# First convolution in three fp32r products of split weights, and half of the weighted rows written by DVE in one operation each

## What was changed

The first convolution is done in three fp32r products as well, in a common form for both layers: ACT copies the high halves of its five weights, DVE subtracts the low halves into the place of the weights themselves, and `h1`, its transpose, the adjacencies (straight from PSUM) and the aggregate are split too. After the first two bases, the products go basis by basis. Relation rows of chunks 8 to 15 are written by DVE, compare and multiply in one operation; ACT keeps chunks 0 to 7. The ring of weighted rows shrinks from 10 to 6 chunks. For the last four chunks TensorE does the four first halves, then the four second halves. The last three weights of the second convolution load when parts of the first have been used. The diff, cut to its core:

```diff
-NORM_RING = 10
+NORM_RING = 6
+ACT_CHUNKS = 8
+GROUPED = 12
...
-        loop_w = (raw[2], raw[1])
...
+        w0 = [tile(f"w0_{k}", 2 + k) for k in range(BASES + 1)]
+        w0_lo = [tile(f"w0_lo{k}", 2 + k, F32R) for k in range(BASES + 1)]
+        w0_hi = [tile(f"w0_hi{k}", 7 + k, F32R) for k in range(BASES + 1)]
+        w1 = [tile(f"w1_{k}", k) for k in range(BASES + 1)]
+        w1_lo = [tile(f"w1_lo{k}", k, F32R) for k in range(BASES + 1)]
+        w1_hi = [tile(f"w1_hi{k}", slot, F32R) for k, slot in enumerate((12, 13, 7, 8, 9))]
...
 # sync
+            sp.wait_ge(S["kq_done"], 1)
+            sp.dma_start(w1[0][:], chunks(conv_d[5])).then_inc(ld_conv[5], 16)
             sp.wait_ge(S["v_done"], 1)
+            sp.dma_start(w1[1][:], chunks(conv_d[6])).then_inc(ld_conv[6], 16)
             sp.wait_ge(S["loop0_used"], 1)
+            sp.dma_start(w1[2][:], chunks(conv_d[7])).then_inc(ld_conv[7], 16)
+            sp.wait_ge(S["bases0_used"], 1)
+            for k in range(3, BASES + 1):
+                sp.dma_start(w1[k][:], chunks(conv_d[5 + k])).then_inc(ld_conv[5 + k], 16)
+            sp.wait_ge(S["bases0_used"], 2)
             sp.dma_start(w3[:], chunks(w3_d)).then_inc(ld_w3, 16)
...
 # ACT
+            def high_half(w, w_hi, landed, done, i):
+                act.wait_ge(landed, 16)
+                c = slice(2 * i, 2 * i + 2)
+                act.copy(flat(w_hi[:, c, :]), flat(w[:, c, :])).then_inc(done, 1)
...
-            for c in range(10, EC):
-                weighted(c)
...
+            for layer in range(2):
+                for k in range(3):
+                    if layer == 0:
+                        act.wait_ge(S["mix_done"], k + 1)
+                    else:
+                        act.wait_ge(S["adj_lo"], k + 1)
+                    act.copy(adj_of(adj_hl[:, layer, 0, :, :], k), mixed_of(k, BASES * layer, BASES)).then_inc(S["adj_hi"], 1)
+            for k in range(3):
+                act.wait_ge(S["adj_lo"], 3 + k + 1)
+                act.copy(adj_of(norm_cols[:].rearrange("p (b n) -> p b n", b=1), k), mixed_of(k, 2 * BASES, 1)).then_inc(S["norm_cols_ready"], 1)
+            for c in range(DC):
+                act.wait_ge(S["agg0_done"], c + 1)
+                act.copy(flat(g_hl[:, 0, c, :, :]), agg_banks[c][:]).then_inc(S["g0_hi"], 1)
...
 # DVE
+            def weighted_rows(c):
+                dve.wait_ge(S["t_used"], c - NORM_RING + 1)
+                for j in range(2):
+                    dve.tensor_scalar(type_n[:, c % NORM_RING, j, :], iota[:, 0:2 * P], keys[:, 2, c:c + 1], norm_hl[:, j, c:c + 1],
+                                      ALU.is_equal, ALU.mult).then_inc(S["type_n_rows_v"], 1)
+
+            def low_half(w, w_hi, w_lo, highs, done, k, i):
+                c = slice(2 * i, 2 * i + 2)
+                dve.wait_ge(highs, 2 * k + i + 1)
+                dve.tensor_tensor(flat(w_lo[:, c, :]), flat(w[:, c, :]), flat(w_hi[:, c, :]).bitcast(F32), ALU.subtract).then_inc(done, 1)
...
+            low0(0, 0)
+            low0(0, 1)
+            low0(1, 0)
+            weighted_rows(8)
...
 # PE
+            for c in range(GROUPED, EC):
+                last = type_half(c, 0)
+            last.then_inc(S["t_half"], 1)
+            for c in range(GROUPED, EC):
+                type_half(c, 1).then_inc(S["t_used"], 1)
...
-            for c in range(DC):
-                pe.matmul(agg_banks[c][:], h1[:, c * P:(c + 1) * P], adj[:, 0:BASES, :].rearrange("p b n -> p (b n)"),
-                          start=True, stop=True).then_inc(S["agg_done"], 1)
-            for c in range(DC):
-                pe.wait_ge(g_ready[c], 1)
-                for b in range(BASES):
-                    pe.wait_ge(ld_conv[1 + b], 16)
-                    last = pe.matmul(conv_acc[0][:], g_sb[:, c, b, :], base_w[0][b][:, c, :], start=False,
-                                     stop=(c == DC - 1 and b == BASES - 1))
...
+            def basis(layer, b, w_hi, w_lo, w_ready, k, stop):
+                acc = conv_acc[layer][:]
+                for c in range(DC):
+                    pe.wait_ge(S[w_ready], 2 * k + c // 2 + 1)
+                    pe.matmul(acc, g_hl[:, 0, c, b, :], w_hi[k][:, c, :], start=False, stop=False)
+                    pe.matmul(acc, g_hl[:, 0, c, b, :], w_lo[k][:, c, :], start=False, stop=False)
+                    last = pe.matmul(acc, g_hl[:, 1, c, b, :], w_hi[k][:, c, :], start=False, stop=(stop and c == DC - 1))
+                return last
+
+            aggregate(0, h1_hl, "h1_hi", "h1_lo", "agg0_done")
+            first_bases(0, "g0_hi", "g0_lo", w0_hi, w0_lo, "w0_lo", 1).then_inc(S["bases0_used"], 1)
...
+            basis(0, 2, w0_hi, w0_lo, "w0_lo", 3, False).then_inc(S["bases0_used"], 1)
...
+            basis(0, 3, w0_hi, w0_lo, "w0_lo", 4, True).then_inc(S["conv0_done"], 1)
```

More of the change, by code:

```diff
@@ L29 @@
 ONES_RING = 4
-NORM_RING = 10
+NORM_RING = 6
+ACT_CHUNKS = 8
+GROUPED = 12
 TILE = 8192
-PAIRS = 10 * TILE
+PAIRS = 12 * TILE
 TYPES = PAIRS + 4 * TILE
@@ L35 @@
 ONES = GATE_ROWS + EC * GATES * DSTM * 4
-ARENA = ONES + 10240
-MIX_BLKS = ((0, 1, 2), (3, 4, 5), (6, 7))
+IOTA = ONES + 4096
+KEYS = IOTA + 2048
+ARENA = KEYS + 4096
 NORM, W1, EK, EQ, IDXB, IDXM, S2, COMP, SMALLS = 0, 16, 32, 36, 40, 41, 42, 43, 51
@@ L77, in at, with tile @@
             return nc.alloc_sbuf_tensor_at(name, shape, dt, offset=base + offset)
-        raw = [at(f"raw{i}", [P, DC, D], F32, TILE * i) for i in range(10)]
+        def tile(name, slot, dt=F32):
+            return at(name, [P, DC, D], dt, TILE * slot)
+        wkq, wv = tile("wkq", 0), tile("wv", 1)
         pair_oh = at("pair_oh", [P, EC, D], F32R, PAIRS)
@@ L83, in gnn_stack @@
         type_oh = at("type_oh", [P, ONES_RING, 2 * P], F32, ONES)
[L84 to L94, removed]
-        loop_w = (raw[2], raw[1])
-        base_w = ((raw[3], raw[4], raw[5], raw[6]), (raw[7], raw[8], raw[9], raw[0]))
-        w1 = base_w[1] + (loop_w[1],)
-        w3 = raw[2]
+        iota = at("iota", [P, D], F32, IOTA)
+        eq_b = at("eq_b", [P, 2, 2, P], F32, KEYS)
+        kq_t = at("kq_t", [P, DC, P], F32, KEYS + 2048)
+        w0 = [tile(f"w0_{k}", 2 + k) for k in range(BASES + 1)]
[4 more added lines that the diff above has]
+        w1_hi = [tile(f"w1_hi{k}", slot, F32R) for k, slot in enumerate((12, 13, 7, 8, 9))]
+        w3 = tile("w3", 5)
+        g_hl = at("g_hl", [P, 2, DC, BASES, P], F32R, PAIRS + 2 * TILE)
+        adj_hl = at("adj_hl", [P, 2, 2, BASES, P], F32R, TYPES)
+        h2_hl = at("h2_hl", [P, 2, D], F32R, TYPES + 8192)
+        h1t_hl = at("h1t_hl", [P, 2, DC, P], F32R, GATE_ROWS)
+        h2t_hl = at("h2t_hl", [P, 2, DC, P], F32R, ONES)
+        h1_hl = at("h1_hl", [P, 2, D], F32R, KEYS)
         u_w = sb("u_w", [P, DC, RANK])
@@ L124, in gnn_stack @@
         h1 = sb("h1", [P, D])
-        r6 = sb("r6", [P, 4, D])
+        t_sb = sb("t_sb", [P, 2, D])
         x0 = r1
@@ L138, in gnn_stack @@
         x3 = x1
-        y_sb = r4
+        y_sb = squares = r4
         x4 = h1
@@ L190, in gnn_stack, with adj_of, mixed_of @@
         ld_w3 = sem("ld_w3")
-        g_ready = [sem(f"g_ready{c}") for c in range(DC)]
+        def adj_of(a, k):
+            if k == 2:
+                return a[:, :, 6 * DSTL:8 * DSTL].rearrange("p b (i m) -> p b i m", m=DSTL)
+            return a.rearrange("p b (n i m) -> p b n i m", i=2, m=DSTL)[:, :, 0:3, k, :]
+        def mixed_of(k, b0, n):
+            cols = mix_banks[k][:, 0:(3, 3, 2)[k] * MIXC]
+            return cols.rearrange("p (n b m) -> p b n m", b=2 * BASES + 1, m=DSTL)[:, b0:b0 + n]
         block = ctx.enter_context(nc.Block())
@@ L207, in _ @@
             sp.dma_start(bias_r[:], biases_d[0:3, :].rearrange("(o a) n -> o a n", o=1)).then_inc(S["ld_rows"], 16)
-            sp.dma_start(loop_w[0][:], chunks(conv_d[0])).then_inc(ld_conv[0], 16)
-            for b in range(BASES):
-                sp.dma_start(base_w[0][b][:], chunks(conv_d[1 + b])).then_inc(ld_conv[1 + b], 16)
+            for k in range(BASES + 1):
+                sp.dma_start(w0[k][:], chunks(conv_d[k])).then_inc(ld_conv[k], 16)
             sp.dma_start(u_w[:], chunks(u_d)).then_inc(S["ld_u"], 16)
@@ L298, in _ @@
             act.copy(flat(kq_t[:]), ps_x[:]).then_inc(S["kq_t_ready"], 1)
-            for c in range(3, 7):
-                weighted(c)
+            weighted(3)
+            high0(0, 0)
+            high0(0, 1)
+            weighted(4)
+            weighted(5)
+            high0(1, 0)
             act.wait_ge(S["g_done"], 1)
             act.copy(gates_sb[0:GATES * DSTM, :], ps_g[0:GATES * DSTM, :]).then_inc(S["g_taken"], 1)
+            high0(1, 1)
             act.wait_ge(S["s_done"], 1)
@@ L305, in _ @@
                      ps_s[:, 0:4 * GATES * DSTM].rearrange("p (n w m) -> p w n m", w=GATES, m=DSTM)).then_inc(S["s_taken"], 1)
-            weighted(7)
+            weighted(6)
             act.wait_ge(S["att_max"], 1)
@@ L309, in _ @@
```

(230 more changed lines are left out.)

37 lines of the change are left out of this document (17 added, 20 removed).

## What the kernel has to compute

```python
def _rel_graph_conv(h, src, dst, etypes, norm, basis, comp, bias, loop_w, apply_relu):
    hb = jnp.einsum('nd,bdo->bno', h, basis)          # 4 bases of 512x512
    coef = comp[etypes]                               # 8 relations
    m = coef[:, 0, None] * hb[0][src]
    for b in range(1, basis.shape[0]):
        m = m + coef[:, b, None] * hb[b][src]
    m = m * norm[:, None]
    agg = jax.ops.segment_sum(m, dst, num_segments=n)
    out = agg + bias + h @ loop_w
    if apply_relu:
        out = jax.nn.relu(out)
    return out
...
h = _rel_graph_conv(emb, src, dst, etypes, edge_norm, basis0, comp0, bias0, loop0, True)
h = _rel_graph_conv(h, src, dst, etypes, edge_norm, basis1, comp1, bias1, loop1, False)
```

## The kernel as it stood

| what | value |
|---|---|
| time, median of 3 (lowest to highest) | 99.3 us (99.02 to 99.46) |
| profiled execution: its own time, and its span | 98.97 us, 97.2 us |
| TensorE matmuls busy | 92.2 us (95%) |
| DVE busy | 46.5 us (48%) |
| ACT busy | 45.4 us (47%) |
| share of the chain that ended last: PE, DVE, ACT, DMA | 87%, 5%, 2%, 2% |
| granted TensorE clock | 1.0 |

### Its profile

One profiled execution on the slowest core, in us unless ns is written; L12 is line 12 of the kernel. 1 busy time (PEld: TensorE's weight loads), 2 busy tenths in 40 slices (PEclk: granted clock), 3 DMA queues, 4 the chain that ended last, 5 costly groups with the idle time before them and its releaser, 6 DMA issues.

```text
span 97.2 us, 1131 instructions
## 1 busy us (share of the span) xinstructions
PE 92.2 (95%) x384; PEld 60.3 (62%) x384; DVE 46.5 (48%) x122; ACT 45.4 (47%) x95; POOL 7.4 (8%) x24
## 2 busy tenths in 40 slices
PE   5988999999999999999999999999999999999980
PEld 4754479773548888584444444366888885757840
DVE  0999999108257110220296945935584005327031
ACT  6289253744594994221594495417280001516100
POOL 6773000000000000000000000050000000000000
DMA  1799999999999999200740000000000000000003
GB/s 19 247 336 341 407 387 388 389 388 347 266 367 388 390 384 387 111 0 7 271 161 0 0 0 0 0 0 0 0 0 0 0 0 0 7 0 0 0 0 108
DMA packets 8363, 14.81 MB, mean 152 GB/s; under 512 B 1123, under 2 KB 1379, under 8 KB 8358
## 3 DMA queue, kind: packets, MB, share of 16 engines
q1 hardware_dynamic: 8358, 14.74, 43.3%
HBM read 14.48 MB, written 0.26 MB: 152 GB/s over the span
## 4 chain that ended last, share of the span: by engine, by line
PE 87%; DVE 5%; ACT 2%; DMA 2%; issue 1%; DVEq 0%
PE ps_t L605 14%; PE ps_o L706 14%; PE ps_a L734 4%; PE ps_g L616 4%; PE ps_a L629 4%; PE ps_a L735 4%; PE ps_a L738 4%; PE ps_b L662 4%; PE ps_o L696 4%; PE ps_s L781 2%; PE ps_s L588 2%; PE ps_x L781 2%; PE ps_t L700 2%; DMA ints<-in_ints 2%; ACT L286 1%; PE ps_s L758 1%
## 5 line engine op out<-in xcount | busy, mean ns | idle before, releaser
L605 PE MATMUL ps_t<-pair_oh,type_n 128*128 128x512 f32 x64 | 16.8, 406 | 0.0
L278 ACT ACTIVATE type_n<-type_oh,norm_hl 128x256 fp32r<-128x256 f32 x32 | 13.5, 498 | 4.0 <-DVE type_oh L414 4.0
L706 PE MATMUL ps_o<-raw,r 128*128 128x512 f32 x32 | 14.2, 593 | 0.0
L605 PEld LDWEIGHTS ps_t<-pair_oh,type_n 128*128 128x128 f32 x64 | 11.7, 188 | 3.2 <-issue 0.8
L526 DVE TENSOR_TENSOR w_lo<-raw,w_hi 128x1024 fp32r<-128x1024 f32 x10 | 11.8, 1221 | 3.7 <-ACT w_hi L350 3.7
L706 PEld LDWEIGHTS ps_o<-raw,r 128*128 128x128 f32 x32 | 5.9, 191 | 7.1 <-issue 7.1
L350 ACT CAST w_hi<-raw 128x1024 fp32r<-128x1024 f32 x10 | 10.0, 1049 | 0.0
L414 DVE TENSOR_SCALAR type_oh<-iota,keys 128x256 f32<-128x256 f32 x16 | 5.4, 357 | 4.7 <-ACT type_n L278 4.7
L409 DVE TENSOR_SCALAR pair_oh<-iota,keys 128x512 fp32r<-128x512 f32 x16 | 6.7, 481 | 0.0
L734 PE MATMUL ps_a<-w_hi,g_hl 128*128 128x512 f32 x16 | 6.4, 403 | 0.0
L735 PE MATMUL ps_a<-w_lo,g_hl 128*128 128x512 f32 x16 | 6.3, 391 | 0.0
(11 more groups left out here) (249 smaller groups left out, 136.7 us busy)
## 6 DMA issues: line engine op xcount, KB each, us to landing
raw<-in_conv SPq DMA_DIRECT2D x10, 1024.0 KB, 13.9
raw<-in_wkq SPq DMA_DIRECT2D x2, 512.0 KB, 4.8
raw<-in_wv SPq DMA_DIRECT2D x1, 1024.0 KB, 8.0
raw<-in_w SPq DMA_DIRECT2D x1, 1024.0 KB, 5.1
r<-in_x SPq DMA_DIRECT2D x1, 256.0 KB, 2.7
bias<-in_biases SPq DMA_DIRECT2D x1, 256.0 KB, 9.4
out<-h SPq DMA_DIRECT2D x2, 128.0 KB, 1.7
u_w<-in_u SPq DMA_DIRECT2D x1, 128.0 KB, 13.6
```

Source lines behind the costliest of these rows:

```text
L278: act.activation(type_n[:, c % NORM_RING, j, :], type_oh[:, c % ONES_RING, :], ACT.Copy, scale=norm_hl[:, j, c:c + 1]).then_inc(S["type_n_ ...
L605: last = pe.matmul(ps_t[i][:], type_n[:, c % NORM_RING, j, i * P:(i + 1) * P], pair_oh[:, c, :], start=(c == 0 and j == 0), stop=(c == EC ...
L706: last = pe.matmul(conv_acc[0][:], g_sb[:, c, b, :], base_w[0][b][:, c, :], start=False, stop=(c == DC - 1 and b == BASES - 1))
```

## Forecast, written ahead of the run

TensorE was taken as the bound: 3.5 us saved in products and 0.7 us in aggregation make 4.2 us less, against about 0.4 us of stalls. Predicted time 95.3 us, range 94.5 to 97.0.

## Measured

Change in run time: -4.3%.

The changed kernel took 94.86 us (median of 4, 94.58 to 95.39) against 99.16 us (98.94 to 99.46) for the kernel before: a ratio of 0.9571, 95% interval 0.9533 to 0.9608, so 4.3 us less. The profiled execution took 95.39 us with a span of 93.6 us; it is the slowest of the four, and the one of before (98.97 us, span 97.2 us) was among the fastest of its kernel, so the two spans differ by less than the medians do. The difference stands at the front: the same stretch of weighted sums starts at 29.20 us before and at 30.12 us after; the chain after begins with a small load of 2.88 us, the one before with a load of 1.62 us.

What follows compares the result with a forecast made beforehand.

Steps and rivals of the forecast that it cites:

- TensorE bounds this stretch: From the first convolution's loop product to its last basis, waits run on TensorE without a gap; time is its instructions' sum.
- An fp32 product of 128x512 costs 0.86 us, three fp32r ones 0.68 us: First convolution: 20 loop and basis products save 0.175 us each, 3.5 us; aggregation falls from 3.4 to 2.75 us.
- The weighted rows' matmuls only change order: Weighted sums on TensorE: their matmuls are only reordered, and no saving is counted for them.
- The price falls on ACT and DVE, and fits: Ten high halves at 1.05 us, ten low at 1.22 us, plus splits; ACT loses about 8 us of rows to DVE.
- A stall of 0.4 us: First aggregate's high half queues behind the second layer's adjacency halves on ACT, costing about 0.4 us.
- The second convolution's last weights, loaded later: They load when the first convolution's bases are used and should land some 10 us before they are needed.
- The other side: In-order queues slip; ten late halves at 0.6 us each turn the gain into a loss, 100.5 us; slower 0.04.

## Afterwards

### Why the prediction was right, and where a size was off

The main cause of the measured 4.3 us is the cheaper arithmetic of the first convolution: with it put back to fp32, its splits left out and all else of the change kept, the kernel took 99.05 us instead of 94.86. In the profiles the first convolution, from the loop product to its last basis, shrank from 22.89 to 18.72 us, 4.17 us. Lines of the chain before, at the end of the first convolution and in the second:

```profile
62.77 1.05 PE ps_a L719 x2
...
66.79 0.49 PE ps_a L734
...
81.15 0.62 PE ps_b L751 x2
```

- *TensorE bounds this stretch, so its time is the sum of its instructions.* Right. The chain stays on TensorE through the whole stretch in both profiles. After the change TensorE was busy in all of its 18.72 us, at a granted clock of 1.0.
- *An fp32 product of 128x512 costs 0.86 us, three fp32r ones 0.68 us; 20 of them save 3.5 us, the aggregation 0.7 us.* Right term by term: the two loop parts fell from 1.72 to 1.37 us each (0.70 us), the bases with their small transpositions from 14.07 to 11.30 us (2.77 us; both together 3.47 us), the aggregation from 3.43 to 2.72 us (0.71 us). The mix between the loop parts kept its 1.96 us. The Trainium skill, page "FP8 and Floating Point Precision", section "Matmul Precision", states that true FP32 takes four passes through the array. The trace agrees in kind: 0.86 us is 3.8 times the 0.2275 us of an fp32r product.
- *The weighted rows' matmuls only change order and bring nothing by themselves.* Right. With only the DVE rows added to the kernel before, ACT was busy 6.3 us less and the time was 99.4 against 99.29 us, ratio 1.0012 (0.9985 to 1.0039).
- *The price falls on ACT and DVE, and fits.* Right in the main. The 8 us that ACT was to lose with its rows were 6.3 us, as instructions with a mean of 0.50 us overlap there (16 of them were 6.5 us of busy time). It fits, and the DVE rows are what makes it fit: with the split convolution kept but all weighted rows back on ACT the kernel took 97.93 us, 3 us of the gain gone, as TensorE waited for ACT's queue ahead of the first convolution's loop product. So neither half of the change can be priced alone: the rows are worth 0 without the split and 3 us with it.
- *A stall of 0.4 us where the aggregate's high half queues on ACT behind the second layer's adjacency halves.* This term was mis-sized; it is 0. The adjacency copies took 0.27 to 0.33 us each and the last of the small ones behind them ended at 45.78 us; ACT then waited 1.11 us for TensorE's first aggregate, so nothing queued. The prediction gave no rows for the 0.4 us. ACT after the change:

  ```profile
  45.59 0.19 ACT L380 COPY norm_cols<-ps_g 128x32 f32<-128x32 f32 x1
  46.88 1.08 ACT L383 CAST g_hl<-ps_t 128x512 fp32r<-128x512 f32 x2 [1.11 <-PE ps_t L792]
  ```
- *Left out of the sum:* 0.3 us in the second convolution, 18.38 us before and 18.08 after. It is there as well with the first convolution in fp32 (18.08 us), so it does not come from the first convolution's arithmetic, but from the rest of the change. The chains show where: before, the first basis product came right behind the aggregation and took 0.49 us instead of 0.23, as it began when ACT's first copy of the aggregate ended; after, the transposition of h2 (0.43 us) lies between, and that product took 0.23 us. These 0.26 us are most of the 0.3; that this move alone does it was not run.
- *The second convolution's last weights, loaded later, land some 10 us ahead.* Right: the two were issued from 53.68 us on and landed 5.6 and 7.9 us after their issue, by about 62 us. ACT's copies of them began at 64.62 us, TensorE's products with them at 72.16 us.
- *The other side, queues that slip until ten late halves of 0.6 us each give 100.5 us.* It did not come; its own terms, 99.3 less 4.2 and 6.0 more, add up to 101.1 us. At the end of the first convolution the margin was about 2 us. DVE ended a block of eight low halves at 59.07 us and then waited 1.17 us for ACT's high part of h2, and TensorE's first product that needs DVE's low part in place began at 61.69 us. With a third of the first convolution's basis matmuls left out, 3.65 us of TensorE's work, that margin was used up: TensorE stood idle for 1.52 us until DVE's block and the low part of h2 were done, and the kernel reached about 93.0 us at best, 1.8 us less. The last two of the eight halves belong to a weight that TensorE uses only at 69.44 us, yet the code puts them ahead of the low part of h2; a run with them behind it was not made.

The prediction's terms, 4.2 us less and 0.4 us more than the 99.3 us then known, add up to 95.5 us and not to the 95.3 us it named; that the slip went towards the measured 94.86 us is luck. The stall of 0.4 us that did not come and the 0.3 us that was left out take 95.5 to 94.8 us.

### What to carry to other kernels

Where the chain of waits stays on TensorE without a gap, price a change by matmuls at rates from the same trace: here three fp32r products for one fp32 product gained 21% of each, and the sum for the first convolution, 4.2 us, measured 4.17 us. Then check the helpers' order, not their busy share: at 54% busy ACT could not take back over 6 us of rows without 3 us of loss, since what TensorE needed next stood behind them in the queue. And look for the next bound before shaving further: the slack of DVE's queue at the end of the first convolution was about 2 us, and the next 3.65 us of matmuls were worth only half. That slack runs to the moment when TensorE needs DVE's result, not to the end of the stage before.

### What the runs showed of the hardware that was not expected

```profile
57.00:58.00 1.00, 0.44 (x2) 0.01 (x1) 1.00 (x2) 0.00 (x0) 0.00 (x0) 1.00 0.94 334
58.00:59.00 1.00, 0.04 (x1) 0.07 (x1) 1.00 (x3) 0.00 (x0) 0.11 (x1) 1.00 1.06 391
59.00:60.00 1.00, 1.00 (x3) 0.81 (x4) 0.14 (x1) 0.00 (x0) 1.00 (x2) 0.55 0.99 363
60.00:61.00 1.00, 1.00 (x4) 0.80 (x3) 0.32 (x1) 0.67 (x2) 0.31 (x1) 0.50 1.06 412
61.00:62.00 1.00, 1.00 (x4) 0.71 (x4) 0.84 (x2) 0.74 (x2) 0.00 (x0) 0.50 0.43 166
62.00:63.00 1.00, 1.00 (x7) 0.80 (x6) 0.84 (x2) 0.74 (x2) 0.00 (x0) 0.74 0.00 0
```

The eight aggregation products behind the wait took 3.62 us (58.96 to 62.58), seven of them 0.43 us each, where in the changed kernel they took 1.82 us (61.69 to 63.51) at 0.23 us each. This execution, of 94.49 us, was 1.5 us longer than the two (92.95 and 93.06 us) whose mean granted clock was 1.0. The Trainium skill, page "TensorE: Matmul & The Clock Gate", section "Part 1: The HAM clock gate", says that the throttled state is the default and that activity releases it. These rows agree: from 59 us on TensorE was busy throughout, and from 62.6 to 70 us the granted clock was 1.00 again. The two executions with a clock of 1.0 were not profiled, so how long TensorE waited in them is not shown.

A two-operation DVE instruction was little dearer than a one-operation one: 128x256, compare and multiply by a scalar of each partition into fp32r, took 407 ns on average, where the compare alone, into fp32, had taken 357 ns in the kernel before. ACT's multiplication took 500 ns on top of that compare.
